# Nine wider one-hot columns, a shorter gather head, and the feature tiles moved to the list stage

**Profile.** How to read it: one execution, slowest core, us unless ns; L and a number is a source line. 1 busy time by engine, 2 the same in 40 slices (tenths; PEclk the granted TensorE clock), 3 DMA queues, 4 the chain that set the end, 5 groups by cost and what they waited for, 6 DMA issues and landing times. The chain is left out here.

```text
span 9280.7 us, 85804 instructions
## 1 busy us (share of the span) xinstructions
PE 2579.3 (28%) x14496; PEld 1828.9 (20%) x14497; DVE 4650.5 (50%) x10903; ACT 1374.3 (15%) x3118; POOL 5101.7 (55%) x5045
## 2 busy tenths in 40 slices
PE   4250355555444423332233321222100000001111
PEld 3140123333222223332233321122100000000000
DVE  9578344444444445554445545666544544443222
ACT  0110011111111112221122211222211111110000
POOL 0101245555444366776667766777666665555666
PEclk9999999999999955565555555555555555555555
DMA  0021133333223343345443453334422221123335
GB/s 18 21 56 18 35 81 82 83 80 85 71 70 71 71 81 88 80 86 78 83 85 85 87 76 76 73 71 73 55 47 52 48 51 44 43 39 69 71 71 62
DMA packets 363643, 606.71 MB, mean 65 GB/s; under 512 B 198966, under 2 KB 224355, under 8 KB 363467
## 3 DMA queue, kind: packets, MB, share of 16 engines
q0 software_dynamic: 160960, 376.54, 26.0%
q1 hardware_dynamic: 168186, 189.68, 6.3%
q10 hardware_dynamic: 34449, 40.02, 1.4%
HBM read 528.72 MB, written 25.36 MB: 60 GB/s over the span
## 5 line engine op out<-in xcount | busy, mean ns | idle before, releaser
L2103 POOL DMA_INDIRECT land_a<-table,run_now x1014 | 1455.3, 1435 | 353.4 <-issue 278.1
L2118 POOL DMA_INDIRECT land_r<-table,idx_r x744 | 819.4, 1101 | 271.8 <-issue 219.9
L1322 PE MATMUL bank<-ident,hid 128*128 128x128 f32 x175 | 78.0, 446 | 3161.8 <-issue 1613.9
L2332 PE MATMUL bank<-tab,oh 128*128 128x136 bf16 x5850 | 612.6, 295 | 496.4 <-PEq L2329 443.4
L1866 POOL DMA_INDIRECT land_b<-table,idx_b x624 | 619.4, 993 | 231.4 <-issue 177.8
L1866 POOL DMA_INDIRECT land_a<-table,idx_a x624 | 619.0, 992 | 231.8 <-issue 179.1
L1866 POOL DMA_INDIRECT land_c<-table,idx_c x608 | 608.4, 1001 | 222.5 <-issue 164.3
L1977 PE MATMUL bank<-rel,onehot 64*128 64x128 f32 x1856 | 511.0, 452 | 690.6 <-PEq L1975 520.0
L2332 PEld LDWEIGHTS bank<-tab,oh 128*128 128x128 bf16 x5850 | 574.4, 136 | 548.9 <-issue 546.5
L1322 PEld LDWEIGHTS bank<-ident,hid 128*128 128x128 f32 x175 | 31.8, 182 | 3259.4 <-issue 3259.4
L1977 PEld LDWEIGHTS bank<-rel,onehot 64*128 64x128 f32 x1856 | 449.8, 324 | 1019.3 <-issue 1019.3
(11 more groups left out here) (412 smaller groups left out, 6948.1 us busy)
## 6 DMA issues: line engine op xcount, KB each, us to landing
loc<-el_loc SPq DMA_DIRECT2D x78, 800.0 KB
rows_r<-land_r SPq DMA_DIRECT2D x93, 544.0 KB
typ<-el_typ SPq DMA_DIRECT2D x232, 128.0 KB
attr<-in_edge_attr ACTq DMA_DIRECT2D x75, 343.8 KB
loc_l<-el_loc SPq DMA_DIRECT2D x26, 800.0 KB
land_a<-table,run_now POOLq DMA_INDIRECT x1014
land_r<-table,idx_r POOLq DMA_INDIRECT x744
land_a<-table,idx_a POOLq DMA_INDIRECT x624
```

The lines of the kernel that those rows point to most:

```text
L2103: pool.indirect_dma_start(land_a[:, c, :], None, source, bass.IndirectOffsetOnAxis(ap=run_now[:, c:c + 1].bitcast(U32), axis=0)).then_inc( ...
L2118: pool.indirect_dma_start(land_r[:, c, :], None, source, bass.IndirectOffsetOnAxis(ap=idx_r[:, c:c + 1].bitcast(U32), axis=0)).then_inc(s( ...
L2332: last = pe.matmul(ps_got[g % PSB][:, c * W1:(c + 1) * W1], oh[:, g * BANKC + c], tab[:, g * BANKC + c, x], start=x == 0, stop=x == 2, ski ...
```

**Timings so far.**

| | before |
|---|---|
| median of three runs | 9279.14 us (9265.07 to 9279.15) |
| profiled execution, its span | 9282.36 us, 9280.7 us |
| POOL, DVE, PE, ACT busy | 5101.7, 4650.5, 2579.3, 1374.3 us |
| loop over the 25 runs in the list stage | about 505 to 917 us of the span |
| three convolution passes | about 3205 to 6700 us |
| pass with plain sums | about 8350 to 9280 us |
| mean granted TensorE clock | 0.708 |

**Computes.**

```python
def gat_conv(x, src, dst, W, a_src, a_dst, b):      # three times in a row
    h = (x @ W).reshape(n, H, D)
    e = leaky_relu(sum(h * a_src, -1)[src] + sum(h * a_dst, -1)[dst], 0.2)
    w = exp(e - segment_max(e, dst)[dst])
    alpha = w / (segment_sum(w, dst)[dst] + 1e-16)
    return segment_sum(h[src] * alpha[:, :, None], dst).reshape(n, H * D) + b

# last layer
msgs = (deg_inv_sqrt[row] * deg_inv_sqrt[col])[:, None] * h[row]
out = x + segment_sum(msgs, col)
# the layer before it also needs, per edge, edge_attr @ We and an MLP of the edge's distance
```

**Change tried.**

- Each list gets nine more columns that PE fetches: one more for the last tile, and eight "wide" ones that each take one neighbour out of a group of three tiles (three one-hot matrices, nine matmuls). So PE fetches 34 columns, with 50 one-hot products instead of 25, and the list stage runs a second, narrower search (9 intervals after 25).
- The overflow is then gathered as the first 8 and turns of 4 (13 and turns of 8 before); `rows` has 42 columns (38 before).
- POOL gathers the first columns of the next run ahead of the turns of this one; ACT copies landed rows ahead of the turns' exponentials.
- The softmax weights `wt` are written to a PSUM bank.
- All 75 feature tiles are made in the list stage, none in the convolution passes; three more PSUM banks then hold matmul results there (six instead of four with the one that `wt` takes).
- In the last pass, the same lists: 50 products, 8 first columns, turns of 4.

```diff
-FIRST = 13
-MORE = 8
+FIRST = 8
+MORE = 4
+WIDE = 3
...
-    FEARLY = EC // CB - 2 * NB
+    FEARLY = EC // CB
...
-    PC = NB
+    NW = NB // WIDE
+    PC = NB + 1 + NW
     MC = PC + FIRST
+    OHC = PC + (WIDE - 1) * NW
+    def pieces(c):
+        if c <= NB:
+            return [(c, min(c, NB - 1))]
+        g = c - NB - 1
+        return [(c if k == 0 else PC + (k - 1) * NW + g, g * WIDE + k) for k in range(WIDE)]
...
-                        of_run = keys[0][:, 0:RUN].unsqueeze(1).broadcast_to([P, NB, RUN])
-                        dve.tensor_tensor(below[:], of_run, end_of[:]..., ALU.is_lt)
+                        for to, first, end, n in [(one_each, first_of, end_of, NB), (one_wide, first_of_w, end_of_w, 1 + NW)]:
+                            of_run = keys[now][:, 0:RUN].unsqueeze(1).broadcast_to([P, n, RUN])
+                            dve.tensor_tensor(below[:, 0:n], of_run, end[:]..., ALU.is_lt)
...
-            sc, sh, wt = [bb(name, [P, MC + 1, HEADS]) for name in ("sc", "sh", "wt")]
+            sc, sh = [bb(name, [P, MC + 1, HEADS]) for name in ("sc", "sh")]
+            wt = ps_w[:, 0:(MC + 1) * HEADS].rearrange("p (s h) -> p s h", h=HEADS)
+            got = ps_got if makes_features else ps_got + bank[2:5]
...
                     def gathers(b):
                             gather_first()
                             with pool.Fori(0, turns) as i:
                                 ...
+                            keep_list()
...
+                    gather_first()
+                    keep_list()
                     gathers(0)
...
                     def onehots():
+                        for k in range(1, WIDE):
+                            dve.tensor_scalar(oh[:, PC + (k - 1) * NW:PC + k * NW]..., loc[:, (NB + 1) * P:],
+                                              iota_k[:, k:k + 1], None, ALU.is_equal)
...
-                            exps(0)
-                            take_rows()
-                            with act.Fori(0, turns):
-                                exps(MC - MORE)
-                            take_landed(r + 1)
+                            exps(0)
+                            turns = turns_of_overflow(act, r)
+                            take_rows()
+                            take_landed(r + 1)
+                            with act.Fori(0, turns):
+                                exps(MC - MORE)
...
-            conv_pass(1, after_conv(0), act_to_conv, pe_conv, stage1, table[2], scope, makes_features=FEARLY)
+            conv_pass(1, after_conv(0), act_to_conv, pe_conv, stage1, table[2], scope)
-            conv_pass(2, after_conv(1), act_to_conv, pe_conv, stage1, table[3], scope, makes_features=FEARLY + NB)
+            conv_pass(2, after_conv(1), act_to_conv, pe_conv, stage1, table[3], scope)
```

More of the change, by code:

```diff
@@ L542, in _ @@
                     dve.tensor_tensor(permr[:], row_f[:], info[:, :, 0], ALU.add).then_inc(ch.semaphore, ch.one())
+                    for k in range(WIDE):
+                        dve.tensor_scalar(iota_k[:, k:k + 1], iota_p[:], float(P * k), None, ALU.add).then_inc(ch.semaphore, ch.one())
                     dve.tensor_scalar(permx[:], info[:, :, 0], float(N - 1), None, ALU.min).then_inc(ch.semaphore, ch.one())
@@ L985, in _ @@
                     dve.memset(chosen[:], 0.0).then_inc(ch.semaphore, ch.one())
+                    dve.memset(one_each[:], 0.0).then_inc(ch.semaphore, ch.one())
+                    dve.memset(one_wide[:], 0.0).then_inc(ch.semaphore, ch.one())
+                    dve.memset(first_of_w[:], float((NB - 1) * P * RUN + 1)).then_inc(ch.semaphore, ch.one())
+                    dve.memset(end_of_w[:], float(NB * P * RUN + 1)).then_inc(ch.semaphore, ch.one())
                     dve.memset(ov_i[:], NPAD - 1).then_inc(ch.semaphore, ch.one())
@@ L992, in _ @@
                     dve.wait_ge(ch.semaphore, ch.count)
[L993 to L997, removed]
+                    for to, n, rows_in_one, first in [(0, NB, P, 0), (NB, 1, P, (NB - 1) * P), (NB + 1, NW, WIDE * P, 0)]:
+                        ones_of = iota_r[:, 0:n]
+                        dve.tensor_scalar(base[:, to:to + n], ones_of, float(rows_in_one), float(first), ALU.mult, ALU.add).then_inc(ch.semaphore, ch.one())
+                        dve.tensor_scalar(fill[:, to:to + n], ones_of, float(rows_in_one * RUN), float((first + GN) * RUN + 1), ALU.mult, ALU.add).then_inc(ch.semaphore, ch.one())
+                    for first, end, n, rows_in_one in [(first_of[:], end_of[:], NB, P), (first_of_w[:, 1:], end_of_w[:, 1:], NW, WIDE * P)]:
+                        ones_of = iota_r[:, 0:n]
+                        dve.tensor_scalar(first, ones_of, float(rows_in_one * RUN), 1.0, ALU.mult, ALU.add).then_inc(ch.semaphore, ch.one())
+                        dve.tensor_scalar(end, ones_of, float(rows_in_one * RUN), float(rows_in_one * RUN + 1), ALU.mult, ALU.add).then_inc(ch.semaphore, ch.one())
                     dve.wait_ge(ch.semaphore, ch.count)
@@ L1051, in _ @@
                             dve.wait_ge(ch.semaphore, ch.count)
-                            now = to
+                            dve.tensor_tensor(below[:, 0:n], below[:, 0:n], of_run, ALU.mult).then_inc(ch.semaphore, ch.one())
+                            dve.wait_ge(ch.semaphore, ch.count)
+                            dve.tensor_reduce(best[:, 0:n], below[:, 0:n], AX.X, ALU.max).then_inc(ch.semaphore, ch.one())
+                            dve.wait_ge(ch.semaphore, ch.count)
+                            dve.tensor_tensor(enough[:, 0:n], best[:, 0:n], first[:], ALU.is_ge).then_inc(ch.semaphore, ch.one())
@@ new lines, in _ @@
+                            dve.wait_ge(ch.semaphore, ch.count)
+                            dve.tensor_tensor(to[:, 0:n], enough[:, 0:n], best[:, 0:n], ALU.mult).then_inc(ch.semaphore, ch.one())
+                            dve.wait_ge(ch.semaphore, ch.count)
+                            for k in range(-(-n // 8)):
+                                left_in = 2 if now == 1 else 1
+                                dve.match_replace(keys[left_in][:], to[:, 8 * k:8 * k + 8], keys[now][:], 0.0).then_inc(ch.semaphore, ch.one())
+                                dve.wait_ge(ch.semaphore, ch.count)
+                                now = left_in
@@ L1057, in _ @@
                                 to = 3 - now
-                                dve.match_replace(keys[to][:], chosen[:, 32 + 8 * k:40 + 8 * k], keys[now][:], 0.0).then_inc(ch.semaphore, ch.one())
+                                dve.match_replace(keys[to][:], chosen[:, 40 + 8 * k:48 + 8 * k], keys[now][:], 0.0).then_inc(ch.semaphore, ch.one())
                                 dve.wait_ge(ch.semaphore, ch.count)
                                 now = to
-                        dve.tensor_scalar(some[:], chosen[:, 32:], 0.0, 0.0, ALU.is_gt, ALU.add, accum_out=over_n[:, bass.ds(r, 1)]).then_inc(ch.semaphore, ch.one())
+                        dve.tensor_scalar(some[:], chosen[:, 40:], 0.0, 0.0, ALU.is_gt, ALU.add, accum_out=over_n[:, bass.ds(r, 1)]).then_inc(ch.semaphore, ch.one())
                         dve.scalar_tensor_tensor(spare_k[:], chosen[:], 0.0, fill[:], ALU.is_equal, ALU.mult).then_inc(ch.semaphore, ch.one())
@@ L2028, in conv_pass @@
             prod = bb("prod", [P, MC, D])
-            sc, sh, wt = [bb(name, [P, MC + 1, HEADS]) for name in ("sc", "sh", "wt")]
+            sc, sh = [bb(name, [P, MC + 1, HEADS]) for name in ("sc", "sh")]
+            wt = ps_w[:, 0:(MC + 1) * HEADS].rearrange("p (s h) -> p s h", h=HEADS)
             sum_w = bb("sum_w", [P, HEADS])
+            got = ps_got if makes_features else ps_got + bank[2:5]
+            full = len(got)
             sizes = [min(BANKC, NB - g) for g in range(0, NB, BANKC)]
+            columns = [range(g, min(g + BANKC, PC)) for g in range(0, PC, BANKC)]
             def turns_of_overflow(engine, r):
@@ L2091, in _, with copied @@
                     ch = Chain(s("pool_chain"))
+                    def copied():
+                        pool.wait_ge(ch.semaphore, ch.count)
+                        pool.sem_inc(ch.semaphore, -ch.clear())
                     def gather_first():
@@ L2097, in gather_first, with keep_list @@
                         pool.sem_inc(s("land_a_free"), -1)
[L2098 to L2101, removed]
+                        pool.tensor_copy(idx_a[:], run_idx[:, 0:FIRST]).then_inc(ch.semaphore, ch.one())
+                        copied()
                         for c in range(FIRST):
                             pool.indirect_dma_start(land_a[:, c, :], None, source,
-                                                    bass.IndirectOffsetOnAxis(ap=run_now[:, c:c + 1].bitcast(U32), axis=0)).then_inc(s(f"got_a{number}"), 16)
+                                                    bass.IndirectOffsetOnAxis(ap=idx_a[:, c:c + 1].bitcast(U32), axis=0)).then_inc(s(f"got_a{number}"), 16)
+                    def keep_list():
```

(73 more changed lines are left out.)

75 lines of the change are left out of this document (39 added, 36 removed).

**Forecast.** The prediction took POOL's gathers to bound the convolution passes, the last pass looking alike. It summed 9279 - 560 (convolutions) - 140 (last pass) + 115 (lists) = 8694 us and predicted 8690 us, between 8470 and 8960.

**Outcome.** New time over old: 0.9299, so faster.

The change made the kernel faster: 8615.88 us (8600.98 to 8636.32) against 9270.5 us (9243.67 to 9285.97) for the kernel before on the same chip, medians of eight executions each. The ratio is 0.9299, with a 95% interval of 0.9284 to 0.9314, a gain of 655 us. The profiled execution has a span of 8616.2 us.

What follows compares the result with a forecast made beforehand.

Steps and rivals of the forecast that it cites:

- 560 us gained in the convolution passes: Convolution passes: fewer POOL gathers, less one more turn per run, gain 7.5 us on each of 75 runs, 560 us.
- 140 us in the last pass: Last pass: the same lists gain 5.5 us on each of 25 runs, 140 us.
- 115 us lost in the lists: List stage: second search with small operations adds about 4 us per run, 100 us; contention from features adds 15 us.
- The step that failed: Convolution passes: 6.5 gathers saved per run at 1.1 to 1.4 us each plus gap, about 10 us of POOL.
- The nine columns: Overflow lists: nine more columns from PE cut gathers from about 23 to some 16.5 per run, with about 2.1 turns.
- The features: List stage: 50 more tiles take 360 us, about as long as the rest of the loop; they hardly add, 15 us.
- The doubled matmuls: Convolution passes: PE's doubled matmuls run beside the turns; no cost was counted for them.
- The way to lose: Most runs need three turns waiting in single buffers, up to 2 us longer; lists cost 200 us: about 9500 us; slower 0.10.

**Why the prediction was right about the time and wrong about the cause.**

**The time.** Forecast were 8690 us (8470 to 8960); measured were 8616 us. The terms were 560 us gained in the convolution passes, 140 us in the last pass and 115 us lost in the lists; measured were 560, 184 and 82 us. That the first term came out to the microsecond is luck: most of what was measured there has another cause than the one it was worked out from.

**The step that failed** is the one that put the 560 us down to gathers taken away, at "1.1 to 1.4 us each". The softmax weights in PSUM, one item in the list of what changes, had no term in the sum. They are the main cause of the measured gain: moved alone into the kernel before, they gave a ratio of 0.9606 (354 us; in the profiles the convolutions and the layer behind them went from 5151.6 to 4752.0 us); put back into SBUF in the changed kernel they cost 3.4 points (0.9639 against 0.9299). With the weights left in SBUF, all the rest of the change gained 258 us in that stretch (5151.6 to 4893.5 us), not 560. The columns added to the kernel before by themselves weren't run, so what they alone bring there stays open.

How the weights do it: DVE's multiplication of the fetched rows by the weights lasts 5.2 us per run of the kernel before either way. With both inputs in SBUF a gather that started beside it took 4.89 us instead of 0.95; with the weights in PSUM four gathers passed beside it. Over the three passes POOL is busy with gathers for 394 us less, their number unchanged (2274.7 to 1880.7 us), and the passes waited for those gathers: ACT stood 827 us before landed rows in the kernel before, and 475 us with the weights moved. In the changed kernel it is mostly POOL's copy of list columns that the multiplication held: 305.9 us over 123 copies with the weights in SBUF, 40.2 us with them in PSUM.

The Trainium skill has a rule that fits, in SBUF — State Buffer, section Who interferes with whom: "A DVE instruction with two SBUF inputs contends with a GpSimd instruction that reads SBUF". The trace agrees (4.89 us beside the multiplication with both inputs in SBUF, 0.95 us with one in PSUM; 5.33 us for a copy from SBUF to SBUF that takes 0.20 us undisturbed); the gathers here read their index column from SBUF.

**How it could have been read beforehand.** The row of the first gathers gave a mean of 1435 ns; the same gathers have a median of 945 ns and a longest of 6021. A mean half above the median says that a few are waiting for something, and fewer gathers are no cure for that unless they are the waiting ones. The prediction took the mean as the price of a gather.

**The nine columns** were right in kind: from the kernel with features, banks and weights changed but neither columns nor new order (0.9592) to the same with the columns (0.9260) they bring 3.3 points. Of that the last pass has 188 us (909.5 to 721.8), more than the 140 forecast, with 1.64 turns per run where 2.1 were guessed; the convolutions have 150 us (4678.3 to 4528.6), far less than the 560 forecast; the lists give back 48 us (first convolution gather at 3241.3 and 3289.5). POOL didn't stay the bound: in the changed kernel it is busy for 509 us of the second pass's 990, while DVE does 672 us of work and waits for leftovers besides.

**The features** were right as a cost: 75 tiles end at 908 us, and the last search of the list loop begins at 988 us with them and at 986 us with 25 tiles only. That their leaving frees PSUM banks had no term. The banks bring nothing by themselves with 25 columns (features and banks alone: 1.0024), but with 34 columns, three banks instead of six cost two points (0.9504 against 0.9299). The doubled matmuls, which were to run "beside the turns" at no cost, need them for that: with three banks ACT waited 1084 us for full banks, with six 632.

**The new order** was given no term and has no gain: with it undone the kernel took a ratio of 0.9260 instead of 0.9299. It does take away ACT's wait for landed rows (827 us over 74 waits before, none after), but it puts the leftovers behind the next run's first gathers; without the columns, so with 13 of those gathers, DVE waited 1002 us for leftovers in the new order and 97 us in the old, and the new order cost all that the rest had gained (1.0066 against 0.9592). That the small loss with 8 has the same reason is argued from this, not shown.

**The way to lose**, three turns per run that wait through single buffers, didn't come: there were 1.64.

**What to carry to other kernels.**

Where GpSimd issues indirect DMAs beside VectorE, compare the mean of a gather with its median and look at what VectorE runs beside the long ones; moving one input of a long two-input instruction to PSUM costs that instruction nothing here (5222 and 5225 ns) and gives the gathers back. Look at GpSimd's small copies as well: one that took 0.20 us alone took 5.33 us beside the multiplication. When several parts of a change each could explain a gain, undo each by itself and do the suspect alone: undoing the columns alone (1.0066) looked like proof for the wrong theory, since the new order, left in place, cost 4.7 points without them.

**What the runs showed of the hardware.**

- The stretching follows the place of the inputs, not the length of the instruction: beside additions of `prod` with both inputs in SBUF, a gather was still stretched (2.75 us) in the kernel whose multiplication no longer did it. Those additions are left as they are; a form that reads one of them from PSUM wasn't tried.
- Two-input instructions aren't the only ones that do it. In the changed kernel a gather is stretched to 1.71 us beside the comparison that makes the one-hot matrices, whose one wide input lies in SBUF:

```profile
3418.41 1.71 POOL L2138 DMA_INDIRECT land_a<-table,idx_a  x1 [0.30 <-issue]
...
3418.64 1.35 DVE L2185 TENSOR_SCALAR oh<-loc,iota_p 128x4352 bf16<-128x4352 f16 x1 [0.26 <-issue]
```

- In the profile of the changed kernel the granted clock of TensorE is 0.50 of full speed, its 1.2 GHz level, all through the first attention layer, where it was 1.00 in the profile of the kernel before (2.4 GHz). The busier list stage, 402 of 405 us of matmuls, isn't shown to be the reason: with three banks, and with the weights in SBUF, the list stage has 401 and 404 of 405 us and the layer 1.00, and the kernel before with the weights in PSUM has 95 of these 405 us and 0.50 in the layer. The layer took no longer for the lower clock: from the first store to the first convolution gather 2229 us went by after, 2234 before. Nor did the whole kernel: one execution at a mean clock of 0.626 took 8617.91 us, one at 0.762 took 8618.16 us.
